# Attention and routed feed-forward on one core: the context transposed by DMA instead of by TensorE

**Trace summary.** One profiled execution on the slowest core, in us unless ns is written; L12 is line 12 of the kernel. 1 busy time (PEld: TensorE's weight loads), 2 busy tenths in 40 slices (PEclk: granted clock), 3 DMA queues, 4 the chain that ended last, 5 costly groups with the idle time before them and its releaser, 6 DMA issues.

```text
span 528.5 us, 10591 instructions
## 1 busy us (share of the span) xinstructions
PE 488.3 (92%) x3794; PEld 352.3 (67%) x3794; DVE 325.5 (62%) x703; ACT 311.6 (59%) x579; POOL 284.4 (54%) x380
## 2 busy tenths in 40 slices
PE   6999999999246799999999999999999999999995
PEld 5778788878124556846855864874784685586484
DVE  6678888875788285476457547538547645634720
ACT  3666677765660096188269249429618827926921
POOL 3727999994401426816736654662672572664055
PEclk9999999998555799999999999999999999999998
DMA  7520765533393337917925854861881782693024
GB/s 227 166 64 19 209 190 160 160 83 79 85 307 107 94 104 208 171 20 189 178 35 159 153 88 121 141 130 43 188 157 20 201 168 32 172 110 42 0 32 51
DMA packets 91930, 64.20 MB, mean 121 GB/s; under 512 B 53045, under 2 KB 87801, under 8 KB 91897
## 3 DMA queue, kind: packets, MB, share of 16 engines
q1 hardware_dynamic: 78976, 46.41, 32.6%
q0 software_dynamic: 12288, 17.05, 20.6%
q10 hardware_dynamic: 632, 0.31, 0.2%
HBM read 35.83 MB, written 16.91 MB: 100 GB/s over the span
## 4 chain that ended last, share of the span: by engine, by line
PE 58%; DVE 6%; issue 6%; POOL 3%; ACT 1%; another core or an unknown queue 1%; DMA 1%; POOLq 0%; DVEq 0%
PE bank L1023 56%; POOL out L455 2%; DVE junk L824 2%; PE bank L1276 1%; DVE oneh L908 1%; DMA out<-yo,ids_s 1%; DVE w1l L816 1%; DVE passed L836 0%; ACT xn L490 0%; ACT thr L582 0%; ACT asign L589 0%; POOL pool_tick L454 0%; PE bank L1263 0%; DVE junk L864 0%
## 5 line engine op out<-in xcount | busy, mean ns | idle before, releaser
L1023 PE MATMUL bank<-w2h,xres 128*128 128x256 f16 x1024 | 169.2, 273 | 1.0 <-DVE yt L982 1.0
L1023 PE MATMUL bank<-exT,w1h 128*128 128x512 f16 (+1 forms) x528 | 155.1, 377 | 4.0 <-DVE exT L1009 3.6
L1023 PE MATMUL bank<-w2l,xres 128*128 128x256 f16 x512 | 139.6, 273 | 0.0
L968 DVE TENSOR_TENSOR xres<-g,xres 128x512 f16<-128x512 f32 x128 | 87.6, 690 | 58.6 <-ACT xres L609 48.5
L455 POOL DMA_INDIRECT out<-yo,ids_s x64 | 101.5, 1586 | 23.4 <-issue 22.7
L1023 PEld LDWEIGHTS bank<-w2h,xres 128*128 128x128 f16 x1024 | 100.2, 98 | 13.7 <-DVE yt L982 1.3
L622 ACT ACTIVATE yo<-yt,ge 128x256 f32<-128x256 f32 x64 | 32.5, 508 | 119.7 <-DVE yt L982 92.2
L1023 PE MATMUL bank<-exT,w1l 128*128 128x512 f16 (+1 forms) x264 | 99.4, 377 | 0.0
L605 ACT ACTIVATE g<-bank,b1e 128x512 f32<-128x512 f32 x128 | 88.4, 691 | 17.8 <-PE bank L1023 12.7
L1023 PEld LDWEIGHTS bank<-exT,w1h 128*128 128x128 f16 x528 | 51.9, 99 | 61.9 <-issue 4.4
L609 ACT ACTIVATE xres<-bank,b1e 128x512 f16<-128x512 f32 x128 | 87.7, 685 | 0.0
(11 more groups left out here) (210 smaller groups left out, 765.4 us busy)
## 6 DMA issues: line engine op xcount, KB each, us to landing
w1r<-in_L_ffn_W SPq DMA_DIRECT2D x8, 1024.0 KB
w2r<-in_L_ffn_W SPq DMA_DIRECT2D x8, 1024.0 KB
ctx<-in_ctx SPq DMA_DIRECT2D x8, 512.0 KB, 4.8
xres<-in_x SPq DMA_DIRECT2D x8, 512.0 KB, 5.8
rows_d<-xrow SPq DMA_DIRECT2D x8, 512.0 KB, 3.4
out<-xres SPq DMA_DIRECT2D x4, 1024.0 KB, 9.1
b_bc<-in_L_ffn_b SPq DMA_DIRECT2D x8, 128.0 KB, 4.6
ex<-rows_d,ids POOLq DMA_INDIRECT x64
```

The costliest lines, as they stand in the source:

```text
L968: dve.tensor_tensor(hid[1][:, f, h * 512:(h + 1) * 512], g32[:, u % 2, :], hid[0][:, f, h * 512:(h + 1) * 512], ALU.subtract).then_inc(s[" ...
L1023: last = pe.matmul(out, lhs(a, c), rhs(b, c), start=i == 0, stop=i == len(terms) - 1)
```

**Starting point.**

- median of 3 runs: 529.36 us (528.86 to 533.63)
- the profiled execution: 530.2 us, span 528.5 us
- attention phase: about 10 to 133 us of the span
- 58 to 82 us: PE, VectorE, ScalarE, GpSimd busy: 23.73, 20.62, 15.77, 22.46 of 24.00 us
- same stretch: granted clock, DMA share: 1.00, 0.72
- load of one pair's context (512 KB), issue to landing: 4.8 us
- DMA transpose of one tile's rows, issue to landing: 2.5 us

**Reference program.**

```python
# x, ctx: (16, 256, 256) f32, so 4096 rows of 256
Q = layernorm(x) @ Wq + bq;  K = ctx @ Wk + bk;  V = ctx @ Wv + bv
x = x + softmax(Q @ K.T / sqrt(256)) @ V          # per batch of 256 rows
xt = layernorm(x)                                  # second norm
S = sigmoid(xt @ Wg).T                             # 8 experts
G, I = top_k(S, 1024)                              # each expert takes 1024 of 4096 rows
out = (gelu(xt[I] @ W1 + b1) @ W2 + b2) * G        # W1: 8 x 256 x 1024
x = x + scatter_add(out at I)
```

**Change tried.** The context is no longer transposed by TensorE, apart from pair 0. ScalarE and VectorE split the context as it lies (rows on partitions) into `crow`, SyncE's queue transposes `crow` tile by tile into one of two `cT` buffers (the second buffer and `crow` lie in the space of `oneh`, which is used only after the attention phase). In stage n the context of pair n+2 is split; in stage 0 that of pair 1 as well. On SyncE's queue the four transposes of context n+2 come after the loads of that stage and after the transposes and the store of the second norm's rows; those of context 1 come ahead of stage 0. The rows `xrow` have two buffers instead of one.

```diff
@@ -112,12 +112,12 @@
         ctx = sb("ctx", [P, 2, TP, D])
         xn = sb("xn", [P, TP, D])
         xn2 = sb("xn2", [P, 2, TP, D])
-        xrow = sb("xrow", [P, TP, 2, D], F16)
+        xrow = sb("xrow", [P, 2, TP, 2, D], F16)
         st12 = sb("st12", [P, 2, 2, 6]); st1, st2 = st12[:, 0], st12[:, 1]; st2L = sb("st2L", [P, 2, 2, 6])
         rstd12 = sb("rstd12", [P, 2, TP]); rstd1, rstd2 = rstd12[:, 0], rstd12[:, 1]; nmr1 = sb("nmr1", [P, TP])
         rstd2L = sb("rstd2L", [P, 2, TP]); nmr2L = sb("nmr2L", [P, 2, TP])
         xT = [sb(f"xT{i}", [P, DC, PAIR], F16) for i in "hl"]
-        cT = [sb(f"cT{i}", [P, DC, PAIR], F16) for i in "hl"]
+        cT0 = sb("cT0", [P, 2 * DC, PAIR], F16)
         gT = [sb(f"gT{i}", [P, DC, PAIR], F16) for i in "hl"]
         v = [sb(f"v{i}", [P, 2, TP, D], F16) for i in "hl"]
         prob = sb("prob", [P, TP, S])
@@ -154,6 +154,9 @@
         hi_e = sb("hi_e", [P, NT])
         oneh = sb("oneh", [P, NT, P], BF16)
         inhi = sb("inhi", [P, NT, KT])
+        spare = oneh[:].rearrange("p t k -> p (t k)").bitcast(F16)
+        crow = spare[:, 0:2 * TP * D].rearrange("p (t a d) -> p t a d", t=TP, a=2)
+        cT = [cT0, spare[:, 2 * TP * D:4 * TP * D].rearrange("p (c k) -> p c k", c=2 * DC)]
         val = sb("val", [P, NT, 2, KT], BF16)
         idp = sb("idp", [P, 2, KT])
         ids = sb("ids", [P, KT], I32)
...
@@ -213,6 +216,8 @@
 
             return 0 <= k - shift < NP
 
+        ST_XN = s["st_xn0"], s["st_xn1"]
+        C_T = s["c_t0"], s["c_t1"]
         LD_X, LD_C = (s["ld_x0"], s["ld_x1"]), (s["ld_c0"], s["ld_c1"])
 
         def landed(n):
@@ -246,9 +251,20 @@
                 sp.dma_start(xres[:, i * TP:(i + 1) * TP, :], xv[:, i * TP:(i + 1) * TP, :]).then_inc(LD_X[i], 16)
             sp.dma_start(bv_bc[:], bv_d.partition_broadcast(P)).then_inc(s["ld_bv"], 16)
 
+            def context_T(m):
+
+                sp.wait_ge(s["c_lo"], m + 1)
+                if m >= 2:
+                    sp.wait_ge(s["v_mm"], m - 1)
+                for t in range(TP):
+                    sp.dma_start_transpose(cT[m % 2][:, :, t * P:(t + 1) * P], crow[:, t].rearrange("p a d -> p (a d)")).then_inc(C_T[m % 2], 16)
+
             def body(n, k):
                 if n + 2 < NP:
-                    sp.wait_ge(s["c_tr"], n + 1)
+                    if n:
+                        sp.wait_ge(s["c_lo"], n + 1)
+                    else:
+                        sp.wait_ge(s["c_tr"], 1)
                     sp.dma_start(ctx[:, n % 2], cv[:, tiles(n + 2), :]).then_inc(LD_C[n % 2], 16)
                     sp.wait_ge(s["ln1_st"], 2 * (n + 1))
                     sp.dma_start(xres[:, tiles(n + 2), :], xv[:, tiles(n + 2), :]).then_inc(LD_X[n % 2], 16)
@@ -258,13 +274,18 @@
                     sp.dma_start(w2r[:, :, :], w2_d[0].rearrange("(c p) f -> p c f", p=P)).then_inc(s["ld_w2"], 16)
                 if runs(n, k, 2):
                     sp.wait_ge(s["row_lo"], TP * (n - 1))
+                    rows = xrow[:, n % 2]
                     if n - 2 < LAST:
                         if n >= 3:
                             sp.wait_ge(s["l_mm"], n - 2)
                         for t in range(TP):
-                            sp.dma_start_transpose(x2T[:, :, t * P:(t + 1) * P], xrow[:, t].rearrange("p a d -> p (a d)")).then_inc(s["row_t"], 16)
-                    sp.dma_start(rv[:, tiles(n - 2), 0:D], xrow[:].rearrange("p t a d -> p t (a d)").bitcast(F32)).then_inc(s["st_xn"], 16)
-
+                            sp.dma_start_transpose(x2T[:, :, t * P:(t + 1) * P], rows[:, t].rearrange("p a d -> p (a d)")).then_inc(s["row_t"], 16)
+                    sp.dma_start(rv[:, tiles(n - 2), 0:D], rows.rearrange("p t a d -> p t (a d)").bitcast(F32)).then_inc(ST_XN[n % 2], 16)
+
+                if n + 2 < NP:
+                    context_T(n + 2)
+
+            context_T(1)
             phase_a(body)
             sp.wait_ge(s["gate_r"], 1)
             sp.dma_start(rv[:, :, D:D + E], gate[:, :, :]).then_inc(s["st_gate"], 16)
...
@@ -365,22 +387,23 @@
 
             def split_rows(m, meanwhile=None):
 
-                if m >= 1:
-                    pool.wait_ge(s["st_xn"], 16 * m)
-                    pool.wait_ge(s["row_t"], 16 * TP * min(m, LAST))
+                if m >= 2:
+                    pool.wait_ge(ST_XN[m % 2], 16 * (m // 2))
+                    pool.wait_ge(s["l_mm"], min(m - 1, LAST))
+                rows = xrow[:, m % 2]
                 if m < LAST:
-                    pool.tensor_copy(xrow[:, :, 0, :], xn2[:, m % 2]).then_inc(s["row_hi"], TP)
+                    pool.tensor_copy(rows[:, :, 0, :], xn2[:, m % 2]).then_inc(s["row_hi"], TP)
                 else:
                     for t in range(TP):
-                        pool.tensor_copy(xrow[:, t, 0, :], xn2[:, m % 2, t]).then_inc(s["row_hi"], 1)
+                        pool.tensor_copy(rows[:, t, 0, :], xn2[:, m % 2, t]).then_inc(s["row_hi"], 1)
                 if meanwhile:
                     meanwhile(m + 1)
                 pool.wait_ge(s["row_hi"], TP * (m + 1))
                 if m < LAST:
-                    pool.tensor_tensor(xrow[:, :, 1, :], xn2[:, m % 2], xrow[:, :, 0, :], ALU.subtract).then_inc(s["row_lo"], TP)
+                    pool.tensor_tensor(rows[:, :, 1, :], xn2[:, m % 2], rows[:, :, 0, :], ALU.subtract).then_inc(s["row_lo"], TP)
                 else:
                     for t in range(TP):
-                        pool.tensor_tensor(xrow[:, t, 1, :], xn2[:, m % 2, t], xrow[:, t, 0, :], ALU.subtract).then_inc(s["row_lo"], 1)
+                        pool.tensor_tensor(rows[:, t, 1, :], xn2[:, m % 2, t], rows[:, t, 0, :], ALU.subtract).then_inc(s["row_lo"], 1)
 
             def normed_rows(m):
 
...
@@ -504,6 +528,13 @@
                     for h in range(2):
                         act.wait_ge(s["v_mm"], n + 1 + h)
                         act.activation(v[0][:, n % 2, 2 * h:2 * h + 2], D_[:, h, :].rearrange("p (b d) -> p b d", d=D), ACT.Identity).then_inc(s["v_hi"], 1)
+
+            def split_context(m):
+
+                act.wait_ge(LD_C[m % 2], landed(m))
+                if m >= 2:
+                    act.wait_ge(C_T[(m - 1) % 2], 16 * TP * ((m - 1) // 2 + (m - 1) % 2))
+                act.activation(crow[:, :, 0, :], ctx[:, m % 2], ACT.Copy, scale=XS).then_inc(s["c_hi"], 1)
 
             def w1_hi(e, c):
                 act.activation(w1[0][:, c], w1r[:, c], ACT.Copy, scale=FS).then_inc(s["w1_hi_s"], 1)
@@ -518,7 +549,7 @@
             hi(wkT[0].rearrange("p c d -> p (c d)"), B_[:, 1, :], "wqk_tr", "wk_hi", 2, scale=AS)
             hi(wqcT[0], wqc, "wqc_s", "wqc_hi", DC)
             hi(w_hi[:], w_raw[:, 2], "ld_wv", "w_hi_s", 16, scale=AS)
-            hi(cT[0][:], C_[:], "c_tr", "c_hi", 1, scale=XS)
+            hi(cT0[:, 0:DC], C_[:], "c_tr", "c_hi", 1, scale=XS)
             hi(m_w[0][:].rearrange("p c d -> p (c d)"), A_[:, 0, :], "m_mm", "m_hi", 1, scale=1.0 / AS)
             apply_ln1(0)
             evict_v(0)
@@ -532,6 +563,7 @@
                         act.wait_ge(s["g_mm"], DC * n + c + 1)
                         act.activation(gT[0][:, c, :], A_[:, c, :], ACT.Identity, bias=ub[:, c:c + 1]).then_inc(s["g_hi"], 1)
                 if k == 0:
+                    split_context(1)
                     act.wait_ge(s["ld_wg"], 16)
                     act.activation(wg16[:, :, 0:E], wg[:], ACT.Copy, scale=AS).then_inc(s["wg_hi_s"], 1)
                     act.wait_ge(s["const2"], 5)
@@ -544,8 +576,8 @@
                     apply_ln1(n + 1)
                 if runs(n, k, 0) and 0 < n < NP - 1:
                     evict_v(n)
-                if runs(n, k, -1):
-                    hi(cT[0][:], B_[:], "c_tr", "c_hi", n + 2, scale=XS)
+                if n + 2 < NP:
+                    split_context(n + 2)
                 if n in (NP - 3, NP - 2):
                     act.wait_ge(s["ld_w1"], 16)
                     w1_hi(0, n - (NP - 3))
@@ -683,7 +715,7 @@
             dve.wait_ge(LD_X[0], landed(0))
             for h in range(2):
                 stats(0, st1, "ln1", h)
-            lo(cT[1][:], C_[:], cT[0][:], "c_hi", 1, "c_lo", XS)
+            lo(cT0[:, DC:], C_[:], cT0[:, 0:DC], "c_hi", 1, "c_lo", XS)
             lo(m_w[1][:].rearrange("p c d -> p (c d)"), A_[:, 0, :], m_w[0][:].rearrange("p c d -> p (c d)"), "m_hi", 1, "m_lo", 1.0 / AS)
 
             def small_results():
@@ -758,6 +790,8 @@
                         dve.wait_ge(s["g_hi"], DC * n + c + 1)
                         dve.scalar_tensor_tensor(gT[1][:, c, :], A_[:, c, :], ub[:, c:c + 1], gT[0][:, c, :],
                                                  ALU.add, ALU.subtract).then_inc(s["g_lo"], 1)
+                if k == 0:
+                    lo(crow[:, :, 1, :], ctx[:, 1], crow[:, :, 0, :], "c_hi", 2, "c_lo", XS)
                 if n == NP - 1:
                     low_v()
                 if runs(n, k, 1):
@@ -776,8 +810,8 @@
                     dve.wait_ge(s["xbv"], n)
```

(33 more changed lines are left out.)

**Outcome.** The changed kernel takes 551.2 us (median; 548.9 to 553.5) against 529.9 for the kernel before: 4.0% slower, with a 95% interval of the ratio from 1.037 to 1.043. The profiled execution has a span of 550.4 us, 21.9 more than before.

A forecast was written before the change was run, and what follows sets the result against it. A ScalarE and VectorE ring of 13.63 us, not TensorE, was taken to bound the attention phase. 529.4 + 10.4 (first stage) - 1.1 (stage 6) = 538.7 us, 8 times in 10 between 534.5 and 543.5.

The forecast's parts named there:

- Stage 0: First stage splits two contexts; first row maxima move from 24.82 to about 35.2 us, a loss of 10.4 us.
- The middle stages: Middle stages of the attention phase: given nothing, neither gain nor loss, with each context there a stage ahead.
- SyncE's work per stage: SyncE's queue in later stages: some 12.6 of 13.6 us (two times 5.2, 0.6, 0.5 and 1.1).
- its old cost: VectorE's part of splitting context 2, ahead of the first row maxima: 1.2 us.
- TensorE's transposes off the path: Seven blocks, at most 7.3 us, outside the ring: no middle-stage gain; if TensorE set the period, 6 to 7 us back.
- a ring of ScalarE and VectorE: Attention phase: maxima, exponentials, evictions, norm, V's low half, attended sum and context's low half repeat every 13.63 us without slack.
- Stage 6: Only stage 6 loses its context step on VectorE, giving back about 1.1 us.
- The second row buffer: Removes a wait on GpSimd that the ring doesn't hold; no term in the sum.
- The clock: Were the clock to fall in the gap, or SyncE's queue to fall behind, 542 us or more; no separate chance given.

The follow-up runs named there:

- both repairs: Changed kernel with each pair's loads issued one stage earlier and a second buffer for the split context: 534.9 us, ratio 1.0099 to the kernel before.

**Why the prediction missed the size.**

**The main cause.** The order of one DMA queue, and one buffer behind it, made ScalarE wait 21.9 us for four contexts: each load stood behind DMA transposes on SyncE's queue. The changed kernel took 551.2 us. With the loads issued one stage earlier and a second buffer for the split context it took 534.9, so the two together account for about 16 of the 21 us lost (529.4 to 530.5 us before). Neither does it alone: the loads moved alone gave 544.0 us, the buffer alone 552.7. By the traces the loss is made up of 10.0 us before the first row maxima and 12.5 in the three stages after stage 2. The other stages give 1.1 back, 2.3 are added between the last maxima and the start of the search, and the rest is 1.8 shorter. Of the 2.3, 1.6 are the last router products, which come 11.36 instead of 9.76 us after the last maxima (TensorE waited 1.70 us for its rows by DMA); the other 0.7 lie behind them, where the granted clock was 0.50 from 150 to 157.6 us (0.61 in the kernel before from 128 to 133.9). Why the rows were late was not followed up.

**Stage 0: right in mechanism and in size, though two small errors offset each other.** It was forecast that the transposes of context 1 would stand ahead of the load of context 2, that ScalarE and VectorE would split context 2 ahead of the first maxima in program order, and that these would move from 24.8 to 35.2 us. They came at 34.83. The transposes were issued from 23.4 (22.9 forecast), the load at 28.6 (28.1), and its split began at 32.6 (33): half a microsecond late at the start, and a load that landed after some 4 us and not 4.8. One hold was overlooked: with the load issued ahead of the transposes the first maxima still came only at 31.5 us, as the single split buffer is full until context 1 is transposed; with a second buffer they came at 27.6.

**The middle stages: this step failed.** The prediction added up SyncE's work per stage, some 12.6 of 13.6 us, and concluded that each context would be there a stage ahead. The conclusion does not follow from such a sum. What is a stage ahead is the transposes of a context; the load behind them on the queue is that of the next context, which ScalarE wants in the very next stage, about 9.4 us after the maxima (when V's high half is done). The trace of the kernel before already gave the time: rows ready about 1.2 us after the maxima, then transposes 5.2, store 0.6, transposes 5.2, load 3.8 to 4.8 to land, so 16 to 17 us after the maxima, and 7 us late. The trace of the changed kernel shows a wait of 7.02 us at the first such stage, then 3.66 and 2.80. The sum itself was also low in one of the three stages: the work came to 12.8, 15.2 and 13.0 us, as four transposes beside loads took 7.50 us and the next four 6.04. A queue that has time for its work can still deliver it too late; the deadline of each entry has to be checked, and so has the buffer that it fills. Putting the context's transposes ahead of the rows', with the loads early and one buffer, only moved the wait: TensorE waited 6.7 us for the router's rows, and the kernel took 543.2 us.

**What the waits brought with them.** Of the 12.5 us in the middle some 7.8 are the three waits themselves (13.5 us, less the 1.9 us that ScalarE waited at the same place of each stage in the kernel before, for TensorE's transposes). Some 3.0 are VectorE and GpSimd in each other's way: the subtraction for a context's low half took 2.88 and 1.95 us instead of 1.23, and once GpSimd, whose own subtraction had taken 2.92 us instead of 2.13, gave ScalarE a scale 0.6 us late. The prediction had given this subtraction its old cost at its new place. About 1.5 are TensorE at a lower clock. These shares are read from the traces and not tested by a run each.

**TensorE's transposes off the path: right for most of it.** It was forecast that a ring of ScalarE and VectorE, and not TensorE, repeats each 13.4 to 13.6 us, so that taking away seven blocks of eight transposes would bring nothing. In the changed kernel the two stages without a wait for a context took 13.16 and 13.42 us against 13.42 and 13.50, the second of them at a granted clock of 1.00: 0.3 us came back, about what VectorE had waited there for the half that hung on these transposes (0.18 us a stage). With the waits removed and the eight transposes given back to TensorE for nothing, two middle stages kept their 14.24 and 14.11 us to 0.01 us, though the whole was 2.5 us longer, 1.1 of it in stage 1, where TensorE had just come late. So the blocks are free where TensorE has slack and cost something where it hasn't.

**Stage 6: forecast 1.1 us back, measured 1.3** (12.29 instead of 13.63), and 0.6 of it went again in the next.

**The second row buffer:** forecast as neutral; put alone into the kernel before it gave 0.34% (527.1 against 529.4 us), at the end of the phase.

**The clock** was named as a risk, and it was low after TensorE's waits; its two levels are 1.2 and 2.4 GHz, and a value between them is a mix. In the changed kernel TensorE waited 4.2 us for the transposed context 1; the mean granted clock was then 0.72 from 28 to 34 us and 0.78 from 34 to 40, and the stage still took 13.16 us, so no cost of it shows there. In the middle it had stood for 5.3 us; the clock was then 0.55 and 0.60 from 78 to 86 us, eight transposes of 128x128 took 1.97 us instead of 1.04, and V's high half was done 10.4 us after the maxima instead of 9.4. The next stage shows the same with some 0.5 us. With both repairs the wait of 4.2 us is still there, and TensorE's products of 128x512 then took up to 0.63 us instead of 0.38 (0.72 from 28 to 34 us). That stage took 14.86 us instead of 13.42: there the late and slow start of TensorE was no longer hidden.

**What to carry to other kernels.**

For each entry of an in-order queue write down when it is ready, how long the entries ahead of it take, when it lands and when its reader wants it; an occupancy below one proves nothing. A load whose buffer is free goes ahead of work that waits for another engine. Where a removed wait uncovers another (here the buffer behind the load), the two must be removed together to see what either is worth.

**What the runs showed of the hardware that was not expected.**

The forecast took VectorE's subtraction for the low half as costing the same when its source moved from PSUM to SBUF (1.22 us in both cases). Alone that is so, but beside GpSimd it isn't. In the changed kernel, by the timelines of GpSimd and VectorE:

```profile
95.46 2.34 POOL L386 TENSOR_TENSOR xres<-xres,bv_bc 128x1024 f32<-128x1024 f32 x1
96.00 2.88 DVE L680 SCALAR_TENSOR_TENSOR oneh<-ctx,oneh 128x1024 f16<-128x1024 f32 x1 [1.85 <-ACT oneh L537]
```

VectorE started 0.54 us into GpSimd's addition, and ended 1.08 us after it: nearly all of its 1.23 us of work came after GpSimd had finished. The same stands in stage 0 with both repairs, where it is 1.3 of the 2.8 us still lost before the first maxima:

```profile
24.26 2.35 POOL L391 TENSOR_TENSOR xres<-xres,bv_bc 128x1024 f32<-128x1024 f32 x1 [1.21 <-ACT xn L511]
25.16 2.54 DVE L685 SCALAR_TENSOR_TENSOR oneh<-ctx,oneh 128x1024 f16<-128x1024 f32 x1 [1.79 <-ACT oneh L542]
```

The other order is seen with both repairs, where GpSimd starts second and pays 0.79 us (2.92 instead of 2.13), and VectorE, the first, 0.15 (1.37):

```profile
96.94 1.37 DVE L685 SCALAR_TENSOR_TENSOR exT<-ctx,exT 128x1024 f16<-128x1024 f32 x1
...
97.38 2.92 POOL L408 TENSOR_TENSOR xrow<-xn,xrow 128x1024 f16<-128x1024 f32 x1 [0.15 <-POOL xrow L400]
...
111.48 2.13 POOL L408 TENSOR_TENSOR xrow<-xn,xrow 128x1024 f16<-128x1024 f32 x1 [0.15 <-POOL xrow L400]
```

The last row is the same instruction in stage 6, in which VectorE splits no context. The Trainium skill, page "SBUF — State Buffer", section "Who interferes with whom", says that a VectorE instruction with both inputs in SBUF contends with a GpSimd instruction that reads SBUF, and that the second to issue blocks until the first is done. By that rule, the trace agrees, in both orders, with 2.88 and 2.92 us; the kernel before read the context from PSUM and its seven subtractions took 1.22 or 1.23 us each.

It explains, as far as a trace can, why the middle stages took 14.1 us and not 13.6 with both repairs. In the middle stages of the kernel before, GpSimd had only 0.30 to 0.54 us a stage in which it waited for VectorE's statistics. With both repairs it is busy without such a wait, from one scale computation at 74.48 to the next at 88.61, and 0.79 of these 14.1 us are the blocked part; without it the work would come to 13.3 us, below the 13.6 of the ring. No run took that contention away by itself, so this last step is read from the traces and not tested.
